# First layer of a four-block transformer kernel: wait for the first input alone, make the signs of three weights where they are used, put the bias chunks around the last root

## The chip, the cores and the metric

The kernel runs on one NeuronCore of a Trainium2 chip. The metric is device time in microseconds of one execution. The kernel before takes 2157.8 us (median of three runs).

The engines are called as the profile calls them: PE is TensorE (PEld its weight loads), DVE is VectorE, ACT is ScalarE, POOL is GpSimd, SP is SyncE, and a name with q behind it is the queue of an engine, from which it issues DMAs.

## The reference, cut to what matters

Four macaron blocks follow each other on x of 4 x 256 x 512 floats: half a feed-forward step, an attention, half a feed-forward step. The change lies in the first block, whose feed-forward step multiplies by matrices of signs:

```python
def conn_dense(kernel, x):
    w = jnp.where(kernel, 1.0, -1.0)
    return x @ w
def ei_dense(x, kernel, scale, p):          # p = 0.8: the first 410 inputs, then the rest
    xx = jnp.concatenate([x_exc, -p / (1.0 - p) * x_inh], axis=-1)
    return scale * conn_dense(kernel, xx)
h = s0 * conn_dense(k0, x)
h = jax.nn.relu(h) * 2.0
h = ei_dense(h, k1, s1, P)
h = jax.nn.relu(h) * 2.0
return ei_dense(h, k2, s2, P)
...
x = x + 0.5 * _L0_ffn_ref(_layernorm(x), k0, s0, k1, s1, k2, s2)
x = x + _L0_attn_ref(_layernorm(x), w_qkv, b_qkv, w_dense, b_dense)
x = x + 0.5 * _L0_ffn_ref(_layernorm(x), k0, s0, k1, s1, k2, s2)
x = x + 0.5 * _L1_ffn_ref(...)              # and so on through block 3
```

Two small things of other layers matter too: the attention of block 0 adds a bias to its projections, and the feed-forward step of block 2 adds a low-rank term only to the batches that a table of start indices selects.

## The kernel before, in words

**Layers.** `LAYERS` lists twelve layers: 0 is l0f (the sign layer), 1 is l0a (the attention of block 0), 2 is l0f again, 3 is l1f and so on. Each engine runs its own program through `layers(...)`, with a hook `pre(l)` ahead of layer l. The order of the work is written out by hand on each engine; engines meet by semaphores (`E.sig` and `E.need`, or `then_inc` and `wait_ge` on a named one). `E.link` makes the engine wait for its own instruction before the next.

**Precision.** Each matrix is split into a high and a low part, so a product takes several matmuls per tile. On DVE `ln_lo` (L1206) and `hidden` (L1255) make the low parts of activations, on POOL `split` (L653 the high part, L654 the low part) those of weights.

**Head of the program.** SP issues the four batches of x (512 KB each, L666), with the bytes of the three boolean matrices after the first (L668), then the weight chunks. POOL issues ten small loads (L705), makes `ident`, `identb` and `ones65`, waits for all ten loads, and fills `facs`, six columns of factors (2, -1, 4, -2 and two that depend on the row, L716 to L721); the signal `consts` comes behind that. DVE waits for all four batches of x, normalises batch 0 (`ln_rows`, L1185 to L1200), waits for `consts`, makes the signs of all three matrices from the bytes (L1623, 12 instructions, in `wA`), makes the low part of the transposed input (`ln_lo`, L1206), counts the start indices for block 2 (L1629 to L1633, 10 small instructions), and only then enters layer 0. PE waits for `consts`, transposes (L1646), waits for all three sign matrices (`wdq` of 3) and enters layer 0.

**Layer 0.** For each batch b of 4 the step is: `hidden(b,0)` (32 matmuls), the transposes of the next batch (L1668), `output(b-1)` (16 matmuls), `hidden(b,1)` (32 matmuls). The norm of batch b+1 goes round through four engines: DVE takes the moments (`moments`, L1230 to L1237, signal `mv`), POOL takes the inverse root with three Newton steps (`newton`, L761 to L768, signals `rn` and `rr`), ACT centres and scales (L926, L935), PE transposes. DVE also unpacks the codes of layer 3 in between (`unpack`, L1298 to L1320).

**POOL's own order.** Between the four roots of layer 0 POOL prepares the chunks of layer 1's weights, which SP has loaded into two slots of `stage`: chunks 0 to 4 behind root 0, 5 to 9 behind root 1, 10 to 12 behind root 2, none behind root 3. Chunks 10 to 12 are bias chunks (`prepare`, kind "bias", L733 to L736: seven instructions, all but one on a single row). Behind root 3 come the four causal masks (L774, L778), then the one bias chunk of layer 3 (`b1f`), then the dequantisation of layer 3's weights (L798 to L801), which runs far into layer 1. There PE transposes its four results (L1780) at fixed slots of the attention loop.

**Start of layer 1.** PE waits for the masks (`consts` of 2) and for all 13 chunks (`chunks_ready(pe, done["l0a"])`, in `pe_pre`), and DVE writes the pads (L533 to L537) when the last result of layer 0 is in x.

```python
for n in range(4):
    newton(0, n)
    if n == 3:
        causal_masks()
    straight("l0a", 5 * n, 5 * n + 5 if n < 3 else None)
straight("b1f")
```

## Time and profile before

| | |
|---|---|
| median of three runs | 2157.8 us (2152.89 to 2157.98) |
| the profiled execution's own time | 2153.86 us |
| its span, first to last instruction | 2152.1 us |
| PE busy | 1944.3 us, 90% of the span |
| DVE, ACT, POOL busy | 1285.7, 1035.7, 726.4 us |
| mean granted clock of PE | 0.933 |
| chain that ended last | PE 79%, DVE 6%, ACT 4%, issue 4%, POOL 3%, DMA 2% |
| layer 0 | from 0 to 113.4 us of the span |
| layer 1 | from 113.4 to 398.7 us |

Times in the text are microseconds from the start of the span. A row of the timeline gives the start, the duration, the engine, the line, the operation and its tiles, how many of them were merged, and in brackets the idle time before it and what ended it. The granted clock is the share of full speed that PE's clock was given in a stretch: 1.00 is 2.4 GHz and 0.50 is 1.2 GHz, the two levels.

### The profile page before, as it was taken

Reading aid. Unit: us, or ns where it says so; the run is one execution under the profiler, and the core shown is the slowest. Engines: PE = TensorE matmul, PEld = TensorE weight load, DVE = VectorE, ACT = ScalarE, POOL = GpSimd, SP = SyncE. Lnnn points to the kernel's source line nnn. Section 1 sums busy time; section 2 is a strip of 40 time slices with the busy share of each in tenths; the row PEclk is TensorE's granted clock in tenths of the full one; section 3 lists DMA queues with packets and bytes.
Section 4 is the critical chain, followed back from the end, with each engine's and each line's share of the span. In section 5 each row is a group of like instructions: output and inputs, shape, how many; then the busy total and the mean of one; then the engine's idle time right before and its main releaser. Section 6 shows DMA issues by size and latency. Waiting matters only on the chain.

```text
span 2152.1 us, 37541 instructions
## 1 busy us (share of the span) xinstructions
PE 1944.3 (90%) x14840; PEld 1545.1 (72%) x14840; DVE 1285.7 (60%) x2554; ACT 1035.7 (48%) x1847; POOL 726.4 (34%) x1038
## 2 busy tenths in 40 slices
PE   3678998799999999999999999878999969899987
PEld 3656665678787888788878887656777747777765
DVE  4676665365566666666666665465656624766753
ACT  2424444353656655665566555533455533244442
POOL 4899991452223222322232215265000225100001
PEclk9977987797999999999999999999999979899998
DMA  3100000110212111211121212011000111000001
GB/s 93 40 6 2 2 2 2 44 37 18 50 50 59 50 59 50 59 50 60 50 59 50 59 49 54 16 49 59 2 2 2 36 33 42 1 3 2 2 2 40
DMA packets 45677, 72.47 MB, mean 34 GB/s; under 512 B 4768, under 2 KB 14112, under 8 KB 45504
## 3 DMA queue, kind: packets, MB, share of 16 engines
q1 hardware_dynamic: 34480, 51.65, 8.1%
q10 hardware_dynamic: 10544, 17.83, 3.1%
q8 instruction: 119, 1.95, 0.4%
q0 software_dynamic: 480, 0.60, 0.1%
q14 instruction: 54, 0.44, 0.1%
HBM read 67.44 MB, written 2.23 MB: 32 GB/s over the span
## 4 chain that ended last, share of the span: by engine, by line
PE 79%; DVE 6%; ACT 4%; issue 4%; POOL 3%; DMA 2%; ACTq 1%; SPq 0%; DVEq 0%; POOLq 0%
PE PS L1652 50%; PE PS L1883 4%; PE PS L2004 4%; PE PS L1771 3%; PE PS L1845 3%; PE PS L1939 2%; PE PS L1827 2%; ACT fa L996 2%; PE PS L1865 2%; PE PS L1668 1%; ACTq L1049 1%; PE PS L2015 1%; PE PS L2018 1%; PE PS L2016 1%; PE PS L1793 1%
## 5 line engine op out<-in xcount | busy, mean ns | idle before, releaser
L1652 PE MATMUL PS<-wC,xT 128*128 128x256 f32 (+2 forms) x1776 | 302.2, 326 | 8.7 <-DVE xT L1430 4.5
L996 ACT ACTIVATE fa<-PS 128x384 f32<-128x384 f32 (+1 forms) x384 | 181.4, 527 | 230.4 <-PE PS L1848 227.4
L1652 PEld LDWEIGHTS PS<-wC,xT 128*128 128x128 f32 x1776 | 258.0, 198 | 34.6 <-issue 10.1
L1334 DVE TENSOR_REDUCE small<-PS 128x3 f32<-128x384 f32 (+1 forms) x384 | 213.3, 598 | 89.0 <-PE PS L1827 85.4
L653 POOL CAST wC<-stage 128x512 fp32r<-128x512 f32 x97 | 63.3, 652 | 411.3 <-PE PS L1652 237.4
L1652 PE MATMUL PS<-wC 128*128 128x512 f32 x768 | 192.5, 408 | 10.1 <-POOL wC L839 10.1
L1652 PEld LDWEIGHTS PS<-wC 128*128 128x128 f32 x768 | 146.4, 192 | 57.7 <-issue 20.8
L839 POOL TENSOR_TENSOR wC<-fa,wC 128x512 fp32r<-128x512 f32 x64 | 85.2, 1352 | 303.8 <-ACT wC L1117 303.7
L1652 PE MATMUL PS<-xT,wC 128*128 128x256 f32 x1152 | 151.0, 291 | 3.0 <-issue 3.0
L1652 PEld LDWEIGHTS PS<-xT,wC 128*128 128x128 f32 x1152 | 143.1, 194 | 10.4 <-issue 10.4
L1652 PE MATMUL PS<-rt,wC 128*128 128x256 f32 x1152 | 149.7, 289 | 0.0
L1652 PEld LDWEIGHTS PS<-rt,wC 128*128 128x128 f32 x1152 | 141.5, 192 | 7.6 <-issue 7.6
L761 POOL TENSOR_SCALAR small<-small 128x2 f32<-128x2 f32 x34 | 9.1, 268 | 398.4 <-DVE small L1237 362.3
L1652 PE MATMUL PS<-xT,wA 128*128 128x256 f32 x928 | 125.9, 293 | 6.8 <-issue 5.1
L654 POOL TENSOR_TENSOR wC<-stage,wC 128x512 fp32r<-128x512 f32 x97 | 127.3, 1313 | 7.9
L1652 PEld LDWEIGHTS PS<-xT,wA 128*128 128x128 f32 x928 | 117.0, 194 | 15.9 <-issue 14.3
L1771 PE MATMUL PS<-ident,fa 128*128 128x128 f32 x704 | 114.6, 312 | 15.3 <-DVE fa L1389 12.0
L800 POOL TENSOR_SCALAR dq<-dq,small 128x512 f32<-128x512 f32 x60 | 123.4, 2056 | 6.1
L1652 PE MATMUL PS<-rt,wA 128*128 128x256 f32 x832 | 115.8, 298 | 9.6 <-DVE rt L1255 9.6
L1570 DVE SCALAR_TENSOR_TENSOR fa<-PS,small,fa 128x128 f32<-128x128 f32 x384 | 102.3, 342 | 33.0 <-PE PS L2004 31.9
L1652 PEld LDWEIGHTS PS<-rt,wA 128*128 128x128 f32 x832 | 107.5, 199 | 18.9 <-DVE rt L1255 10.9
L1883 PE MATMUL PS<-fa 128*32 128x256 f32 (+1 forms) x1536 | 102.8, 392 | 19.3 <-ACT fa L996 17.8
(269 smaller groups left out, 3849.4 us busy)
## 6 DMA issues: line engine op xcount, KB each, us to landing
fa<-scratch_G ACTq DMA_DIRECT2D x66, 256.0 KB, 4.3
stage<-in_w_l1a_q SPq DMA_DIRECT2D x32, 256.0 KB, 3.2
stage<-in_w_l1a_g SPq DMA_DIRECT2D x32, 256.0 KB, 3.1
stage<-in_w_l1a_o SPq DMA_DIRECT2D x32, 256.0 KB, 2.9
stage<-in_w_l1a_kv SPq DMA_DIRECT2D x17, 256.0 KB, 3.2
stage<-in_w_l2a SPq DMA_DIRECT2D x12, 256.0 KB, 2.8
stage<-in_w_l3a SPq DMA_DIRECT2D x12, 256.0 KB, 2.8
x<-in_x SPq DMA_DIRECT2D x4, 512.0 KB, 10.7
```

The lines of the kernel that those rows point to most:

```text
L653: E.link(e.tensor_copy(hi, staged(slot, ch)))
L654: e.tensor_tensor(lo, staged(slot, ch), f32(hi), ALU.subtract).then_inc(wprep[slot], 1)
L800: E.link(pool.tensor_scalar(dqtmp, idx[:, ot, :], float(c), lut[:, ot, c:c + 1], ALU.is_equal, ALU.mult))
L839: E.sig(pool.tensor_tensor(fcol(1, c), lrs[:, c * 512:(c + 1) * 512], f32(fcol(0, c)), ALU.subtract), "fl")
L996: E.sig(act.activation(V.pt[:, 2 * (i % 2) + j, 0:cols], PS[:, j, 0:cols], ACT.Exp, scale=c["scale"]), "pt")
L1334: E.sig(dve.tensor_reduce(nm[:, o_ % 2, 0:n, h:h + 1].rearrange("p t h -> p (t h)"), PS[:, 2 + j, 0:384 if c["causal"] else 512].rearrange ...
L1570: ins = dve.scalar_tensor_tensor(lM[:, j * 512 + at:j * 512 + at + P], PS[:, bank, at:at + P], w, d, ALU.mult, ALU.mult)
L1652: ins = pe.matmul(dst, a, b_, start=(i == 0), stop=(i == len(terms) - 1), skip_group_check=True)
L1771: ins = pe.transpose(PS[:, bank, n * P:(n + 1) * P], stack[:, t, 2 * pair:2 * pair + 2, :].rearrange("p h c -> p (h c)"), ident)
L1845: pe.matmul(PS[:, j, 0:SEQ], V.kT[64 * j:64 * j + 49, o_, kp, 0:P], V.qT[64 * j:64 * j + 49, o_, pr, :], start=not c["causal"], stop=False ...
L1883: ins = pe.matmul(PS[VWIN * j:VWIN * (j + 1), 6, at + q0:at + SEQ], V.vflat[b % 2][:, w0:w0 + VWIN], V.pt[:, j, kt * SEQ:kt * SEQ + SEQ - ...
L2004: E.sig(pe.matmul(PS[:, bank, :].rearrange("p (h i) -> p h i", h=GH), lk[:, kt * P:(kt + 1) * P], q4[:, :, qt * P:(qt + 1) * P], start=Tru ...
```

## The change

DVE waits for the first batch of x alone (`x_first`), makes the signs of the first matrix with constants as factors, makes the low part of the input, waits for `facs` (now only the two row-dependent columns, with a signal of their own), makes the signs of the second matrix, waits for the other three batches, and enters layer 0. The signs of the third matrix are made in layer 0 behind the moments of its second `next_norm`, ahead of the first `unpack`. The count of start indices moves to `pre(2)`. POOL no longer copies `ident` to `identb`; ACT does. PE waits for each sign matrix ahead of its first product. POOL prepares chunk 10 behind root 2, and chunks 11 and 12 behind root 3 and the masks.

```diff
--- before.py
+++ after.py
@@ -239,7 +239,7 @@
             return ctx.enter_context(nc.sbuf_tensor(name, [parts, cols], dt))
 
         S = {n: sem("s_" + n) for n in [*INCS, *(
-            "x_in consts pads cload u8load l1load wload0 wload1 wprep0 wprep1 wdq wdqT wdqE idx dtr winS tri sp1 spa gin gmm gready gtT gstore osto "
+            "x_first x_in ident consts facs pads cload u8load l1load wload0 wload1 wprep0 wprep1 wdq wdqT wdqE idx dtr winS tri sp1 spa gin gmm gready gtT gstore osto "
             "poolc dvec actc pec").split()]}
         led = Ledger(INCS)
 
@@ -541,6 +541,12 @@
 
                     E.need_layer("res", 0)
                     softmax_pre(l)
+                if l == 2:
+                    E.link(dve.tensor_copy(lcnt[:, 0:4], lst.bitcast(I32)))
+                    for b in range(BATCH):
+                        E.link(dve.tensor_scalar(lcnt[:, 4:8], lcnt[:, 0:4], float(b), None, ALU.is_le))
+                        E.link(dve.tensor_reduce(lcnt[:, 8 + b:9 + b], lcnt[:, 4:8], AX.X, ALU.add))
+                    E.link(dve.tensor_scalar(lmask, lcnt[:, 8:12], rnum, None, ALU.is_equal))
                 if l == 3:
                     dve.wait_ge(S["l1load"], 48)
                     E.link(dve.tensor_copy(winh, winr))
@@ -663,7 +669,7 @@
         @block.sync
         def _(sp):
             for b in range(BATCH):
-                sp.dma_start(x[:, 2 * b:2 * b + 2, :], dram["x"][b].rearrange("(t p) d -> p t d", p=P)).then_inc(S["x_in"], 16)
+                sp.dma_start(x[:, 2 * b:2 * b + 2, :], dram["x"][b].rearrange("(t p) d -> p t d", p=P)).then_inc(S["x_in" if b else "x_first"], 16)
                 if b == 0:
                     sp.dma_start(fa[:, 2048:2048 + 3 * 512].bitcast(I32), dram["k_l0f"]).then_inc(S["u8load"], 16)
 
@@ -704,23 +710,18 @@
             for dst, src in loads:
                 pool.dma_start(dst, src).then_inc(S["cload"], 16)
             E.link(pool.memset(ident, 0.0))
-            E.link(pool.affine_select(out=ident, in_=ident, compare_op=ALU.not_equal, fill=1.0, base=0,
-                                      pattern=[[-1, P]], channel_multiplier=1))
-            E.link(pool.tensor_copy(identb, ident))
+            pool.affine_select(out=ident, in_=ident, compare_op=ALU.not_equal, fill=1.0, base=0,
+                               pattern=[[-1, P]], channel_multiplier=1).then_inc(S["ident"], 1)
             E.link(pool.memset(ones65, 0.0))
             for r in (0, 32, 64):
                 E.link(pool.memset(ones65[r:r + 1, :], 1.0))
+            pool.memset(epscol, EPS).then_inc(S["consts"], 1)
 
             pool.wait_ge(S["cload"], 16 * len(loads))
             E.link(pool.tensor_scalar(scl[:, 3:4], scl[:, 2:3], 0.5, None, ALU.mult))
-            E.link(pool.memset(facs[:, 0:1], 2.0))
-            E.link(pool.memset(facs[:, 1:2], -1.0))
-            E.link(pool.memset(facs[:, 2:3], 4.0))
-            E.link(pool.memset(facs[:, 3:4], -2.0))
             E.link(pool.tensor_scalar(facs[:, 4:5], rfac, 2.0, None, ALU.mult))
-            E.link(pool.tensor_scalar(facs[:, 5:6], rfac, -1.0, None, ALU.mult))
-            pool.memset(epscol, EPS).then_inc(S["consts"], 1)
-            pool.wait_ge(S["consts"], 1)
+            pool.tensor_scalar(facs[:, 5:6], rfac, -1.0, None, ALU.mult).then_inc(S["facs"], 1)
+            pool.wait_ge(S["facs"], 1)
             def prepare(ch, slot, landed, n):
 
                 _, kind, hi, lo = ch
@@ -785,7 +786,7 @@
                 newton(0, n)
                 if n == 3:
                     causal_masks()
-                straight("l0a", 5 * n, 5 * n + 5 if n < 3 else None)
+                straight("l0a", (0, 5, 10, 11)[n], (5, 10, 11, 13)[n])
             straight("b1f")
 
 
@@ -1168,9 +1169,12 @@
                 ln_hi(0)
 
 
+            act.wait_ge(S["ident"], 1)
+            act.activation(identb, ident, ACT.Copy)
             act.wait_ge(S["consts"], 1)
             E.to(None)
             ln_hi(0)
+            act.wait_ge(S["facs"], 1)
             layers(dict(l0f=l0f, ffn=ffn, softmax=softmax, l1a=l1a), pre=lambda l: None)
 
 
@@ -1265,6 +1269,8 @@
                     if b:
                         E.to(l, b - 1)
                         add_res(b - 1, (4, 5), scl[:, 3:4])
+                    if (l, b) == (0, 0):
+                        signs(2)
                     if l == 0:
                         unpack(2 * b)
                     hidden(b, 1)
@@ -1288,6 +1294,13 @@
                     if has_norm(l, b):
                         ln_lo((b + 1) % 2)
                     add_res(b, (2 * (b % 2), 2 * (b % 2) + 1), 0.5)
+
+            def signs(m):
+
+                for k in range(KT):
+                    by = (2.0, -1.0) if m == 0 else (4.0, -2.0) if (k + 1) * P <= EI else (facs[:, 4:5], facs[:, 5:6])
+                    ins = dve.tensor_scalar(w0f[m][:, k, :], kbytes[:, m, k, :], by[0], by[1], ALU.mult, ALU.add)
+                ins.then_inc(S["wdq"], 1)
 
             def unpack(part):
 
@@ -1612,25 +1625,14 @@
 
 
             E.to(None)
-            dve.wait_ge(S["x_in"], 16 * BATCH)
+            dve.wait_ge(S["x_first"], 16)
             ln_rows(0)
-
-            dve.wait_ge(S["consts"], 1)
             dve.wait_ge(S["u8load"], 16)
-            for m in range(3):
-                for k in range(KT):
-                    f = 0 if m == 0 else (2 if (k + 1) * P <= EI else 4)
-                    ins = dve.tensor_scalar(w0f[m][:, k, :], kbytes[:, m, k, :], facs[:, f:f + 1],
-                                            facs[:, f + 1:f + 2], ALU.mult, ALU.add)
-                    if k == KT - 1:
-                        ins.then_inc(S["wdq"], 1)
+            signs(0)
             ln_lo(0)
-
-            E.link(dve.tensor_copy(lcnt[:, 0:4], lst.bitcast(I32)))
-            for b in range(BATCH):
-                E.link(dve.tensor_scalar(lcnt[:, 4:8], lcnt[:, 0:4], float(b), None, ALU.is_le))
-                E.link(dve.tensor_reduce(lcnt[:, 8 + b:9 + b], lcnt[:, 4:8], AX.X, ALU.add))
-            E.link(dve.tensor_scalar(lmask, lcnt[:, 8:12], rnum, None, ALU.is_equal))
+            dve.wait_ge(S["facs"], 1)
+            signs(1)
+            dve.wait_ge(S["x_in"], 16 * (BATCH - 1))
             layers(dict(l0f=l0f, ffn=ffn, softmax=softmax, l1a=l1a), pre=dve_pre(E, dve))
 
 
@@ -1671,6 +1673,8 @@
             def l0f(l):
 
                 def hidden(b, m):
+                    if l == 0 and b == 0:
+                        pe.wait_ge(S["wdq"], m + 1)
                     E.to(l, b)
                     for ft in range(KT):
                         src = (lambda k, s: xT(b % 2, s)[:, k, :]) if m == 0 else (lambda k, s: hid[:, 0, s, k, :])
@@ -1681,6 +1685,8 @@
 
                 def output(b):
                     E.to(l, b)
+                    if l == 0 and b == 0:
+                        pe.wait_ge(S["wdq"], 3)
                     E.need("h2l", 2)
                     E.need("res", 0)
                     for t in range(TT):
@@ -2041,7 +2047,6 @@
             pe.wait_ge(S["consts"], 1)
             E.to(None)
             ln_T()
-            pe.wait_ge(S["wdq"], 3)
             layers(dict(l0f=l0f, ffn=ffn, softmax=softmax, l1a=l1a), pre=pe_pre(E, pe))
 
     led.check()
```

On POOL, around the last root of layer 0. Before (each L733 begins one bias chunk of seven instructions, L761 begins a root and L768 ends it, L774 is the first mask):

```order
86 L768 TENSOR_TENSOR small<-small 128x2
87 L733 CAST bias_attn<-stage 65x512
...
94 L733 CAST bias_attn<-stage 65x512
...
101 L733 CAST bias_attn<-stage 65x512
...
108 L761 TENSOR_SCALAR small<-small 128x2
...
120 L768 TENSOR_TENSOR small<-small 128x2
121 L774 MEMSET mask 128x128
...
129 L733 CAST bias_l1f<-stage 65x512
```

Now (the same instructions stand at L734, L762, L769 and L775):

```order
81 L769 TENSOR_TENSOR small<-small 128x2
82 L734 CAST bias_attn<-stage 65x512
...
89 L762 TENSOR_SCALAR small<-small 128x2
...
101 L769 TENSOR_TENSOR small<-small 128x2
102 L775 MEMSET mask 128x128
...
110 L734 CAST bias_attn<-stage 65x512
...
117 L734 CAST bias_attn<-stage 65x512
...
124 L734 CAST bias_l1f<-stage 65x512
```

Two bias chunks went from ahead of the last root to behind it and behind the masks, and the chunk of layer 3 follows them.

On DVE, from the normalised first batch to the moments of the second. Before (L1200 the normalised rows, L1623 the signs, L1206 the low part, L1629 to L1633 the count, L1230 the moments):

```order
15 L1200 TENSOR_SCALAR fa<-x,small 128x512 x2
16 L1623 TENSOR_SCALAR wA<-fa,small 128x512 x12
17 L1206 TENSOR_TENSOR xT<-PS,xT 128x4x128 x2
18 L1629 CAST small<-small 128x4
...
27 L1633 TENSOR_SCALAR small<-small 128x4
28 L1230 BN_STATS small<-x 128x6 x2
```

Now (L1302 is a sign instruction, L1311 the first instruction of `unpack`):

```order
15 L1204 TENSOR_SCALAR fa<-x,small 128x512 x2
16 L1302 TENSOR_SCALAR wA<-fa 128x512 x4
17 L1210 TENSOR_TENSOR xT<-PS,xT 128x4x128 x2
18 L1302 TENSOR_SCALAR wA<-fa 128x512 x3
19 L1302 TENSOR_SCALAR wA<-fa,small 128x512
20 L1234 BN_STATS small<-x 128x6 x2
...
30 L1302 TENSOR_SCALAR wA<-fa 128x512 x3
31 L1302 TENSOR_SCALAR wA<-fa,small 128x512
32 L1311 MEMSET dq 128x1
```

Of twelve sign instructions four stand ahead of the low part, four behind it, and four ahead of the first `unpack`; the count is gone from here.

On DVE at the start of layer 2, now (L545 to L549 is the count, L1234 the moments):

```order
335 L545 CAST small<-small 128x4
...
344 L549 TENSOR_SCALAR small<-small 128x4
345 L1234 BN_STATS small<-x 128x6 x2
```

The ten instructions of the count stand ahead of the first moments of layer 2, where nothing stood before.

## Rows read from the trace of the kernel before

**Rows 1.** Chain of waits (start, duration, what), 0 to 330 us
```profile
2.78 14.48 DMA x<-in_x
...
70.15 0.56 POOL bias_attn L733
...
113.44 6.48 PE PS L1652 x52
```

**Rows 2.** Timeline, head of the program
```profile
16.23 0.24 POOL L715 TENSOR_SCALAR small<-small 128x1 f32<-128x1 f32 x1 [7.22 <-DMA small<-in_scales]
...
17.28 1.29 DVE L1185 BATCH_NORM_STATS2 small<-x 128x6 f32<-128x512 f32 x2 [17.28 <-DMA x<-in_x]
...
22.18 5.57 DVE L1623 TENSOR_SCALAR wA<-fa,small 128x512 fp32r<-128x512 uint8 x12
...
27.65 1.29 DVE L1206 TENSOR_TENSOR xT<-PS,xT 128x512 fp32r<-128x512 f32 x2
28.85 0.17 DVE L1629 CAST small<-small 128x4 f32<-128x4 int32 x1
...
30.90 1.29 DVE L1230 BATCH_NORM_STATS2 small<-x 128x6 f32<-128x512 f32 x2
...
33.03 0.23 POOL L761 TENSOR_SCALAR small<-small 128x2 f32<-128x2 f32 x1 [15.20 <-DVE small L1237]
```

**Rows 3.** DMA issues, 0 to 1.2 us: count, KB each, us to landing
```profile
x<-in_x SPq DMA_DIRECT2D x1, 512.0 KB, 4.3
```

**Rows 4.** Timeline, DVE in batch 0 of layer 0
```profile
44.12 1.14 DVE L1236 TENSOR_SCALAR small<-small 128x2 f32<-128x2 f32 x1
...
51.88 0.69 DVE L1255 TENSOR_TENSOR rt<-fa,rt 128x512 fp32r<-128x512 f32 x1 [2.73 <-ACT rt L955]
```

**Rows 5.** Timeline, POOL from root 2 to the dequantisation
```profile
70.10 0.60 POOL L733 CAST bias_attn<-stage 65x512 bf16<-65x512 f32 x1
...
77.61 0.61 POOL L733 CAST bias_attn<-stage 65x512 bf16<-65x512 f32 x1
...
90.52 0.22 POOL L761 TENSOR_SCALAR small<-small 128x2 f32<-128x2 f32 x1
...
94.21 0.20 POOL L768 TENSOR_TENSOR small<-small 128x2 f32<-128x2 f32 x1
...
103.47 0.68 POOL L733 CAST bias_l1f<-stage 65x512 bf16<-65x512 f32 x1
...
111.05 2.02 POOL L798 TENSOR_SCALAR dq<-dq,small 128x512 f32<-128x512 f32 x1
```

**Rows 6.** Timeline, DVE and PE around the last root
```profile
80.19 0.17 DVE L1237 TENSOR_SCALAR small<-small 128x2 int32<-128x2 int32 x1
...
95.21 1.97 PE L1668 MATMUL PS<-ident,fa 128*128 128x128 f32 x8 [10.14 <-ACT fa L935]
```

**Rows 7.** Busy time by stretch: us, PE, PEld, DVE, ACT, POOL, PEclk, DMA, GB/s
```profile
96.00:98.00 2.00, 2.00 (x9) 1.80 (x8) 0.93 (x4) 2.00 (x5) 1.52 (x4) 0.50 0.00 0
...
108.40:112.50 4.10, 3.92 (x16) 2.93 (x16) 2.90 (x5) 0.00 (x0) 3.85 (x4) 1.00 0.10 26
```

**Rows 8.** Timeline, PE: third output of layer 0
```profile
96.83 5.66 PE L1652 MATMUL PS<-wA,rt 128*128 128x512 f32 x16
```

**Rows 9.** Timeline, start of layer 2
```profile
400.49 0.17 DVE L1237 TENSOR_SCALAR small<-small 128x2 int32<-128x2 int32 x1
...
401.00 0.30 POOL L761 TENSOR_SCALAR small<-small 128x2 f32<-128x2 f32 x1
```

**Rows 10.** Timeline, last dequantised tile and its use on PE
```profile
330.40 1.27 POOL L801 TENSOR_TENSOR dq<-dq 128x512 f32<-128x512 f32 x1
...
341.25 1.06 PE L1780 MATMUL PS<-ident,dq 128*128 128x128 f32 x4
```

**Rows 11.** Busy time by stretch, two stretches of layer 1
```profile
210.00:220.00 10.00, 10.00 (x114) 6.54 (x110) 4.93 (x11) 3.96 (x8) 9.45 (x7) 0.50 0.01 2
220.00:230.00 10.00, 9.62 (x138) 7.81 (x138) 5.88 (x11) 4.82 (x11) 9.49 (x6) 1.00 0.01 2
```

## The prediction, as it was put on record

> **What bounds the kernel now.** I began with the shares of the page: PE is busy 90% of the span, so a change that touches two small engines at the start can only win where PE stands idle. The chain of waits says where that is. Up to 17.28 us the chain is the transfer of the input [rows 1], then DVE work, and from 70 us on it runs through POOL's bias chunks [rows 1]. The timeline gives the two holes.
>
> The head: DVE starts at 17.28, when the last batch of x has landed. Twelve sign instructions take 5.57 us, the low part 1.2 us, the count of start indices runs from 28.85 to 30.90, and only then come the moments of batch 1 [rows 2]. POOL's first root starts at 33.03 [rows 2]. That root feeds ACT and PE, and PE's second product of layer 0 waits for it, not for the first one's end.
>
> The last root: behind root 2 POOL makes three bias chunks, 70.10 to 90.52, while the moments that root 3 needs are ready at 80.36 (80.19 and 0.17) [rows 5, 6]. PE sits idle for 10.14 us ahead of the transposes at 95.21 [rows 6]. That hole costs twice: PE's granted clock stands at 0.50 (1.2 GHz) behind it, and 16 matmuls of output(2) take 5.66 us, where the same count at 1.00 (2.4 GHz) takes 3.92 us [rows 7, 8].
>
> **The head, part by part.** The first batch of x lands 4.3 us after its issue at 0.8 [rows 3], at 5.1. Normalising takes 4.9 us (17.28 to 22.18 [rows 2]), so DVE is at 10.0; four signs at 5.57 / 12 = 0.464 us each make 11.9; the low part makes 13.2. PE's first product can start there, 15 us earlier, but this is not the gain, because the next thing on the path is the root of batch 1. DVE now waits for `facs`. That comes from POOL's three small instructions behind the ten loads, the first of which starts at 16.23 and takes 0.24 [rows 2]; with links, about 0.29 each, so 17.1. Four signs of the second matrix end at 19.0, the other batches of x are there since 17.28, and the moments of batch 1 start at 19.0 instead of 30.90: **11.9 us less**. Written the other way: the norm of batch 0 (4.9), eight signs (3.7), the low part (1.2) and the count (2.0) leave the path. It is a shift of everything behind it as long as POOL, ACT and PE keep their order. They do; I assume that the weight chunks, which SP loads ahead, are there as well (a late one would show as POOL waiting for a DMA). `identb` on ACT and four memsets off POOL cost nothing: ACT has no work until PE's first transposes.
>
> **The signs of the third matrix** now stand in batch 0 ahead of `unpack`: 4 x 0.464 = 1.9 us on DVE. The cover is 2.73 us of idle time ahead of the low part at 51.88 [rows 4], so free of contention they cost nothing. But DVE and POOL disturb each other here: the same 128x2 instruction that takes 0.17 takes 1.14 at 44.12 [rows 4], beside POOL's work on a weight chunk. I bound it by 0 and by two such delays less the slack, 2 x 1.0 - 0.8 = 1.2, and take **0.5 us more**, in the middle, since one of the chunk's instructions is certain to fall there.
> The Trainium skill (SBUF — State Buffer, Who interferes with whom) has a rule for this: a VectorE instruction in a two-port mode and a GpSimd instruction exclude each other for the whole of the one that came first. By that rule each sign instruction could wait for a whole POOL instruction, which lies at or above my upper bound; the sum would be about 1 us less gain. The row at 44.12 agrees with it.
>
> **The last root.** Counted in the times of before, so without the head's shift. Root 3 can start when one bias chunk is done (77.61) and the moments are there (80.36): at 80.4 instead of 90.52, 10.1 us earlier [rows 5, 6]. PE then comes out of hidden(3,0) at 85 without a hole, its clock stays up, and output(2) takes 3.9 instead of 5.7 us. Layer 0 would end 12 us earlier, at 101.4 instead of 113.44.
> But POOL's work for layer 1 has only changed its order. Root 3 takes 3.9 us (90.52 to 94.4) and ends at 84.3; the masks take 9.1 us (94.4 to 103.47) and end at 93.4; chunks 11 and 12 follow. Two chunks took 90.52 - 77.61 = 12.9 us, and one beside busy DVE took 7.5 (70.10 to 77.61; 103.47 to 110.93 likewise) [rows 5]. So they end between 93.4 + 12.9 = 106.3 and 93.4 + 15.0 = 108.4. I take 107.4, one of each kind. PE waits for all 13 chunks before layer 1, so layer 1 starts at 107.5: **6.0 us less**, and half of what the root gave is handed back as a new hole of about 6 us.
> Behind that hole PE starts layer 1 cold. Its first 52 matmuls took 6.48 us at full clock [rows 1, 7]. The cold stretch behind the 10 us hole cost 5.66 - 3.92 = 1.7 us on 16 matmuls and something on the transposes [rows 6 to 8]. I take **2.0 us more**, between 0 (the clock stays) and 3.2 (half the 6.48).
>
> **The count** moves ahead of the first moments of layer 2. There POOL's root starts at 401.00, 0.34 us after DVE was ready at 400.66 [rows 9]. Ten instructions of 2.05 us (28.85 to 30.90 [rows 2]) less 0.34: **1.7 us more**, and PE waits for that root. Bounds: 0, if PE's own products hide it, and 2.5.
>
> **The dequantisation** starts behind the chunk of layer 3, so relative to PE it comes later. Before: POOL from 111.05, PE from 113.44. Now: POOL from 107.4 + 7.4 = 114.8, PE from 107.5, cold 2. Its last tile ended at 331.67 and PE wanted it at 341.25 [rows 10], a margin of 9.6; POOL is now 3.8 later and PE 4.0 earlier in these times, so 1.8 us are left. Cost 0, but this is the next thing that is late.
>
> **Sum:** -11.9 + 0.5 - 6.0 + 2.0 + 1.7 = -13.7 us. Against the profiled execution (2153.86) this is 2140.2; against the median of the runs (2157.8) it is 2144.1. The runs of before spread over 5 us, so I take the middle, **2142 us**.
>
> **Rivals.**
> *The bias pair does not bind.* If layer 1 starts when layer 0 ends, the second part gives 12 us with no cold start: -11.9 - 12 + 2.2 = -21.7, about 2134. For it: PE's end is what the chain shows today. Against: POOL's sum of 3.9 + 9.1 + 12.9 us behind 80.4 can hardly shrink to end at 101.4. 8%.
> *The head gives less.* Everything hangs on the ten small loads: each microsecond that the last of them lands later than 16.2 is one lost, and a DVE that works from 5 us on is new beside POOL's issues (until 6.9) and beside the chunks. With 4 us lost in the two places together: -9.7, about 2146 to 2148. 15%.
> The Trainium skill (SBUF — State Buffer, SBUF: two separate sides) warns of such a thing: while VectorE is in a two-port mode, GpSimd cannot write the descriptors of its own DMAs. By it the loads could land up to a microsecond or two later; no row of before shows it, since DVE does nothing before 17.28.
> *The attention layer slows down (slower than before).* In layer 1 PE's granted clock moves between the levels: with 0.50 it did 114 matmuls in ten busy microseconds, with 1.00 138 in 9.6 [rows 11], so ten microseconds at the lower level do the work of about 8. The cold start and the later dequantisation change the phase of that. If some 80 us more of it ran at 0.50, at 0.2 us each layer 1 would be 17 us longer: +3, about 2161. It decides from about 65 more microseconds at the lower level. Against it: such stretches followed from the work's own density, which does not change. 4%; a part of it, which leaves 0 to 6 us of gain, 8%.
> *The change does not do what it says.* The early first input alone buys nothing, since the path goes through `facs` and the last batch of x at about the same time, 17.1 and 17.28. This is in the sum; the gain comes from the instructions that left the path.
>
> **How the numbers follow.** Forecast (gain of 10 to 18 us) 65%, first rival 8%, second 15%, third 4% slower and 8% partial. The range takes in the bounds: 2152.9 (the fastest run before) - 21.7 = **2131** below, and 2158.0 - 6 = **2152** above. 0.3% (6.5 us) is about what a measurement of this kernel can tell from no change; 2151.3 is that bound. Faster: 65 + 8 + 15 = 88%. Same: 9%, most of the partial case and the top of the third. Slower: 3%.
>
> **What would show it.** Right: moments of batch 1 near 19 us, first root near 21; PE's idle time of 10 us gone in batch 3 and a new one of 5 to 7 us ahead of layer 1, ended by POOL's last bias chunk; layer 1 from about 95.5 (113.44 - 11.9 + 0.5 - 6.0 = 96.0); L1780's last wait short; the first root of layer 2 about 1.7 us later behind the last result of layer 1. Wrong: `facs` after 18; a root in batches 1 or 2 that waits for DVE; no hole ahead of layer 1; a layer 1 that is not 285 us long (113.4 to 398.7) within 4 us.

## The result and the profile after

The changed kernel takes **2140.96 us** (median of 5 runs, 2135.84 to 2142.32), the kernel before 2153.19 us (5 runs, 2149.83 to 2157.98) beside it. The ratio is 0.9932, 95% interval [0.9912, 0.9953]. The profiled execution of the changed kernel took 2142.32 us, span 2140.6, 11.5 us less than that of before. The forecast was 2142 us for the time and 2140.2 for this execution.

In the timeline of the changed kernel the head reads as follows; these rows answer to [rows 2, 3].

```profile
4.64 1.29 DVE L1189 BATCH_NORM_STATS2 small<-x 128x6 f32<-128x512 f32 x2 [4.64 <-DMA x<-in_x]
...
9.60 1.43 DVE L1302 TENSOR_SCALAR wA<-fa 128x512 fp32r<-128x512 uint8 x4
...
16.04 0.23 POOL L721 TENSOR_SCALAR small<-small 128x1 f32<-128x1 f32 x1 [7.33 <-DMA small<-in_scales]
...
16.88 1.10 DVE L1302 TENSOR_SCALAR wA<-fa 128x512 fp32r<-128x512 uint8 x3 [4.21 <-POOL small L723]
17.89 0.54 DVE L1302 TENSOR_SCALAR wA<-fa,small 128x512 fp32r<-128x512 uint8 x1
18.35 1.28 DVE L1234 BATCH_NORM_STATS2 small<-x 128x6 f32<-128x512 f32 x2
...
20.48 0.23 POOL L762 TENSOR_SCALAR small<-small 128x2 f32<-128x2 f32 x1 [3.63 <-DVE small L1241]
```

DVE starts 12.6 us earlier, but then idles 4.21 us until POOL's factors (`facs`) are there: the small loads, not x, now set the head. The first root stands at 20.48 instead of 33.03.

From the last root to layer 1 (answers to [rows 5, 6, 8] and to the last row of [rows 1]):

```profile
67.32 0.17 DVE L1241 TENSOR_SCALAR small<-small 128x2 int32<-128x2 int32 x1
67.64 0.22 POOL L762 TENSOR_SCALAR small<-small 128x2 f32<-128x2 f32 x1 [2.77 <-issue]
...
73.21 1.27 PE L1670 MATMUL PS<-ident,fa 128*128 128x128 f32 x8 [0.82 <-ACT fa L936]
74.23 3.90 PE L1654 MATMUL PS<-wA,rt 128*128 128x512 f32 x16
...
81.34 0.61 POOL L734 CAST bias_attn<-stage 65x512 bf16<-65x512 f32 x1
...
88.55 0.61 POOL L734 CAST bias_attn<-stage 65x512 bf16<-65x512 f32 x1
...
94.89 0.61 POOL L734 CAST bias_l1f<-stage 65x512 bf16<-65x512 f32 x1
94.93 2.90 PE L1654 MATMUL PS<-wC,xT 128*128 128x256 f32 x12 [5.28 <-POOL bias_attn L737]
...
99.91 1.68 PE L1654 MATMUL PS<-wC,xT 128*128 128x256 f32 x12
...
101.32 2.02 POOL L799 TENSOR_SCALAR dq<-dq,small 128x512 f32<-128x512 f32 x1
```

The hole of 10.14 us ahead of the transposes is 0.82 us, and output(2) takes 3.90 us instead of 5.66. A new hole of 5.28 us stands ahead of layer 1, ended by POOL's last bias chunk; the first twelve matmuls behind it take 2.90 us, and twelve of the same at 99.91, five microseconds later, 1.68.

Later in the timeline, the last dequantised tile [rows 10] and the start of layer 2 [rows 9]:

```profile
319.17 1.26 POOL L802 TENSOR_TENSOR dq<-dq 128x512 f32<-128x512 f32 x1
...
320.58 0.68 PE L1786 MATMUL PS<-ident,dq 128*128 128x128 f32 x4 [2.96 <-POOL dq L802]
...
379.89 0.16 DVE L545 CAST small<-small 128x4 f32<-128x4 int32 x1
...
382.03 1.29 DVE L1234 BATCH_NORM_STATS2 small<-x 128x6 f32<-128x512 f32 x2
...
384.11 0.24 POOL L762 TENSOR_SCALAR small<-small 128x2 f32<-128x2 f32 x1 [1.84 <-DVE small L1241]
```

PE now waits 2.96 us for POOL's tile, a wait that before did not have. The chain of waits on the profile's page, as shares of the span, shows the same:

```profile
PE 72%; POOL 14%; issue 4%; DVE 4%; ACT 3%; DMA 2%; ACTq 1%; POOLq 0%; DVEq 0%
```

POOL had 3% of it before. The chain is followed back from that wait through the whole dequantisation.

**Where the time went** is read best from the lead: how much earlier an instruction starts in the changed execution than the same instruction does in that of before. Beside it stands a second profiled execution of the very same program, the run *twin* below.

| at (start in before) | after: lead, us | twin: lead, us |
|---|---|---|
| first root of layer 0 (33.03) | 12.55 | 12.43 |
| third root (65.87) | 12.27 | 12.03 |
| last root (90.52) | 22.88 | 22.62 |
| start of layer 1 (113.44) | 18.51 | 17.89 |
| last result of layer 1 (398.02) | 18.73 | 17.60 |
| first root of layer 2 (401.00) | 16.89 | 15.76 |
| last root ahead of layer 7's first batch (1474.57) | 18.19 | 16.52 |
| the next root (1766.31) | 11.72 | 15.85 |
| last root (2132.67) | 11.49 | 14.97 |

Up to layer 2 both tell the same story within 1.2 us. The step at layer 7 is another matter: one execution loses 6.5 us there and the other 0.7, with one program. The busy time by stretch shows it in PE's clock (us; PE, PEld, DVE, ACT, POOL with counts; granted clock; DMA share; GB/s). First the whole stretch between the two roots, then three windows in it. After:

```profile
1456.38:1754.59 298.21, 269.28 (x2153) 201.92 (x2151) 161.06 (x299) 131.25 (x256) 32.45 (x47) 0.93 0.06 17
...
1496.50:1501.50 5.00, 5.00 (x34) 4.61 (x34) 0.74 (x2) 1.09 (x2) 0.00 (x0) 0.79 0.00 0
1536.50:1541.50 5.00, 4.88 (x32) 3.09 (x32) 1.29 (x2) 2.13 (x5) 0.00 (x0) 0.50 0.02 5
1541.50:1546.50 5.00, 5.00 (x33) 3.92 (x36) 3.26 (x6) 1.68 (x3) 0.00 (x0) 0.51 0.00 0
```

The twin:

```profile
1458.05:1750.46 292.41, 264.21 (x2150) 198.34 (x2148) 160.57 (x298) 131.42 (x256) 32.43 (x46) 0.94 0.06 17
...
1496.50:1501.50 5.00, 5.00 (x43) 4.62 (x42) 2.49 (x7) 1.09 (x2) 0.00 (x0) 1.00 0.00 0
1536.50:1541.50 5.00, 5.00 (x40) 3.90 (x33) 2.72 (x5) 3.11 (x6) 0.00 (x0) 0.69 0.02 5
1541.50:1546.50 5.00, 4.88 (x52) 3.43 (x50) 4.23 (x8) 2.26 (x6) 0.00 (x0) 1.00 0.00 1
```

PE is busy for nearly all of these windows in both; at 1.2 GHz it gets through 32 or 33 matmuls in 5 us, at 2.4 GHz through 43 or 52. The whole stretch is 5.8 us longer in the first, and 5.1 of them are PE's busy time.

The other nine profiles below fall into the same two groups. Over this stretch root_only, head_only, head_again, b1f_late and masks_head lose 5.9 to 6.4 us against before; count_l1, wait12, b1f_late_alone and b1f_late_again lose 0.7 to 0.9. Each of the three chips that they ran on showed both.

### The profile page after: what moved, and what is told of

It is laid out like the page before. It is cut to its first block, busy times and chain, and to the rows that moved or that the text cites. A ratio compares the mean times of both kernels' runs of the same rounds, so it can differ in the third digit from the quotient of the medians.

```text
span 2140.6 us, 37537 instructions
## 1 busy us (share of the span) xinstructions
PE 1948.9 (91%) x14840; PEld 1549.3 (72%) x14840; DVE 1277.9 (60%) x2554; ACT 1036.4 (48%) x1848; POOL 725.0 (34%) x1033
## 4 chain that ended last, share of the span: by engine, by line
PE 72%; POOL 14%; issue 4%; DVE 4%; ACT 3%; DMA 2%; ACTq 1%; POOLq 0%; DVEq 0%
PE PS L1654 48%; POOL dq L801 6%; POOL dq L802 4%; PE PS L2010 4%; PE PS L1889 3%; PE PS L1945 2%; PE PS L1777 2%; PE PS L1851 2%; ACT fa L997 2%; PE PS L1833 2%; PE PS L1670 1%; PE PS L2022 1%; PE PS L2021 1%; PE PS L2024 1%; PE PS L1871 1%
## 5 line engine op out<-in xcount | busy, mean ns | idle before, releaser
L1654 PE MATMUL PS<-wC,xT 128*128 128x256 f32 (+2 forms) x1776 | 306.2, 328 | 12.2 <-POOL bias_attn L737 5.3
L1654 PE MATMUL PS<-wC 128*128 128x512 f32 x768 | 192.4, 407 | 10.1 <-POOL wC L840 10.1
L762 POOL TENSOR_SCALAR small<-small 128x2 f32<-128x2 f32 x34 | 7.6, 223 | 390.4 <-DVE small L1241 352.6
L1654 PEld LDWEIGHTS PS<-xT,wA 128*128 128x128 f32 x928 | 117.5, 195 | 12.3 <-issue 8.8
```

The lines of the kernel that those rows point to most:

```text
L1654: ins = pe.matmul(dst, a, b_, start=(i == 0), stop=(i == len(terms) - 1), skip_group_check=True)
```

## The experiments

There are ten runs, of seven further kernels and three repeats (twin, head_again, b1f_late_again). Each was timed against the kernel before on the same chip and profiled once. The first four in the table ran together on one chip, the next four on a second, the last two on a third, so a repeat other than twin is never on the chip of its first run. L2 root is the start of the first root of layer 2 in the profiled execution; the lead is against 401.00.

| kernel | median us | ratio to before | layer 1 starts | L2 root (lead) |
|---|---|---|---|---|
| twin | 2141.65 | 0.9953 [0.994, 0.9966] | 95.55 | 385.24 (15.8) |
| head_only | 2143.29 | 0.9962 [0.9949, 0.9976] | 101.89 | 381.79 (19.2) |
| root_only | 2148.16 | 0.9984 [0.9972, 0.9996] | 105.50 | 393.32 (7.7) |
| count_l1 | 2137.13 | 0.9932 [0.992, 0.9944] | 95.21 | 384.30 (16.7) |
| wait12 | 2141.1 | 0.995 [0.9931, 0.997] | 91.22 | 387.23 (13.8) |
| b1f_late_alone | 2138.07 | 0.9933 [0.9914, 0.9952] | 95.63 | 380.00 (21.0) |
| b1f_late | 2131.31 | 0.9908 [0.9889, 0.9926] | 89.06 | 377.70 (23.3) |
| masks_head | 2132.54 | 0.9902 [0.9881, 0.9923] | 92.27 | 377.30 (23.7) |
| head_again | 2143.08 | 0.9945 [0.9923, 0.9966] | 101.08 | 388.92 (12.1) |
| b1f_late_again | 2137.05 | 0.9919 [0.9898, 0.9941] | 88.93 | 374.81 (26.2) |

### The two halves apart, the count, and the same program again

*head_only* keeps the changed head and undoes the order of the bias chunks; *root_only* is the kernel before with the new order alone:

```diff
-                straight("l0a", (0, 5, 10, 11)[n], (5, 10, 11, 13)[n])
+                straight("l0a", (0, 5, 10, 13)[n], (5, 10, 13, 13)[n])
```
```diff
-                straight("l0a", 5 * n, 5 * n + 5 if n < 3 else None)
+                straight("l0a", (0, 5, 10, 11)[n], (5, 10, 11, 13)[n])
```

> The changed kernel with the three bias chunks back ahead of the last root (chunks 10 to 12 behind root 2, none behind root 3); the head, the signs and the count as changed. My theory (the two parts add, and the head is worth what left DVE's path): first root near 20.5 us, last root at 53.6 + 24.7 = 78.3, PE idle about 10 us in batch 3 again, layer 1 from 113.4 - 12.3 = 101.1, no wait for the dequantisation (its margin was 9.6 us before), first root of layer 2 about 10.5 us earlier than before. Time about 10.5 us under before, ratio 0.995. Rival (the head only moves the wait into the chunks, POOL being the bound from the start): layer 1 from 107 or later, ratio 0.998 or more.

> The kernel before with one thing changed: chunk 10 behind root 2, chunks 11 and 12 behind root 3 and the masks. My theory: last root at 80.4 instead of 90.52, PE's hole of 10 us gone, a new one of 5 to 6 us ahead of layer 1, which starts at 107.4 (6.0 us earlier) and cold; then PE waits 2 to 3 us for the last dequantised tile. Time 5 to 6 us under before, ratio 0.9973. Rival (the handed-back part is larger: cold start and dequantisation eat the gain): layer 2 starts within 3 us of before, ratio 0.9985 to 1.0.

Measured: head_only has the first root at 20.11, the last at 77.62 (lead 12.9) and no hole ahead of layer 1. root_only has the last root at 78.18 (lead 12.3, of which 0.8 are an x that landed earlier in this execution), layer 1 at 105.50, and both new waits:

```profile
105.50 2.90 PE L1652 MATMUL PS<-wC,xT 128*128 128x256 f32 x12 [5.28 <-POOL bias_attn L736]
...
331.73 1.08 PE L1780 MATMUL PS<-ident,dq 128*128 128x128 f32 x4 [0.75 <-POOL dq L801]
```

The hole and the cold start belong to the chunks' order, and so does the wait for the tile, though here it is 0.75 us where 2 to 3 were expected. In the medians the order alone is worth 3.0 us (2151.15 to 2148.16), the head alone 7.9 (10.6 when it was run again). For the order 5 to 6 were expected; its ratio, 0.9984, is nearer to the one that the rival gave, while the lead at layer 2, 7.7 us, is not.
The profiled execution of head_only led by 19.2 us at layer 2, which the head cannot explain; head_again, further down, was made for that.

*count_l1* takes the count off the start of layer 2 and puts it behind the pads of layer 1, where DVE waits anyway (with the line gone, the count falls under the `if l == 1:` above it):

```diff
                     E.need_layer("res", 0)
                     softmax_pre(l)
-                if l == 2:
                     E.link(dve.tensor_copy(lcnt[:, 0:4], lst.bitcast(I32)))
```

> The changed kernel with the count of start indices not at the start of layer 2 but at the start of layer 1, behind the pads, where DVE waits for PE, which waits for POOL's bias chunks. My theory: the count's 2 us vanish in that hole; the root of layer 2 comes 2.3 us behind the last result of layer 1 instead of 4.1; 1.8 us under the changed kernel, 14.8 + 1.8 under before by the ratio (0.9932 - 0.0008 = 0.9924). Rival (PE's clock behind the shorter hole gives it back): the same time as the changed kernel within 1 us although the root is earlier.

Its lead is 16.70 at the last result of layer 1 and 16.70 at the root of layer 2: the 1.84 us (18.73 to 16.89) that the changed kernel loses between these two are gone. That settles the count's price. The median is 4.5 us below the twin's, more than the count can give; the rest is taken for scatter between executions (below), which this run does not show. In its profile PE did not wait for the last dequantised tile either: POOL had it ready at 321.90, and PE came at 324.53.

*twin* is the changed kernel, unedited.

> The changed kernel once more, nothing altered, for one question: its profiled execution was 18.5 us ahead of before from 430 us to 1474 us and only 11.5 us ahead from 1608 us on; the loss fell in the first batch of layer 7, in stretches where the granted clock was 0.50. My theory: that is the luck of one execution, and this profile shows a lead at 1474 us and one at 1608 us that differ by another amount (0 to 3 us, or a gain). Rival: the change shifts something for layer 7 (a weight chunk, a slot), and the same 7 us are lost at the same place again.

It gave 2141.65 us, and the table of leads above.

### What binds behind the last root

*wait12* lets PE start layer 1 on 12 of the 13 chunks and wait for the last one, the bias of the output projection, ahead of its first use:

```diff
-                    chunks_ready(pe, done[WREADY[l]])
+                    chunks_ready(pe, done[WREADY[l]] - (1 if l == 1 else 0))
...
+                    if LAYERS[l] == "l0a" and (b, t) == (0, 0):
+                        chunks_ready(pe, done["l0a"])
```

> The changed kernel, but PE waits for 12 chunks ahead of layer 1 and for the 13th (whose columns only the output projection reads) ahead of the first output. My theory (the dequantisation on POOL is now the next bound): layer 1 starts at 90.5, when layer 0 ends, 4.4 us earlier; but POOL's own order is untouched, so the last dequantised tile is ready at 320.4 as before and PE's wait for it grows from 3.0 to 7 to 9 us; layer 2 starts when it did in the changed kernel, within 1 us, and the time is that of the changed kernel within 2 us. Rival (the hole ahead of layer 1 is a cost of its own): layer 2 starts 4 to 6 us earlier, and the time is 4 to 6 us lower.

The timeline of wait12:

```profile
91.22 1.67 PE L1654 MATMUL PS<-wC,xT 128*128 128x256 f32 x12 [1.05 <-DVE x L1221]
...
323.72 1.09 PE L1786 MATMUL PS<-ident,dq 128*128 128x128 f32 x4 [6.58 <-POOL dq L802]
```

The hole is gone and PE starts warm, 3.7 us earlier than in the changed kernel and 4.3 earlier than in the twin. At the dequantised tile it waits 6.58 us instead of 2.96 and 3.33. By POOL's times the twin is the nearer of the two:

```profile
323.13 1.26 POOL L802 TENSOR_TENSOR dq<-dq 128x512 f32<-128x512 f32 x1
324.54 1.09 PE L1786 MATMUL PS<-ident,dq 128*128 128x128 f32 x4 [3.33 <-POOL dq L802]
```

Against it PE reaches the tile 4.1 us earlier (317.14 against 321.21), and the tile is ready only 0.8 us earlier (323.57 against 324.39). Against the changed kernel's own profile the account is another: PE reaches the tile only 0.5 us earlier, and the tile is 3.1 us later. Layer 2 starts at 387.23, 3.1 us later than in the changed kernel and 2.0 later than in the twin, where the same start within 1 us was expected; the rival's 4 to 6 us of gain are out. The time is the changed kernel's. So an earlier start of layer 1 bought nothing here, since PE then waited for POOL's tile.

*b1f_late_alone* takes the bias chunk of layer 3 from ahead of the dequantisation to behind it, and leaves the hole; *b1f_late* is this and wait12 together:

```diff
-            straight("b1f")
             ...
+            straight("b1f")
+
             E.need_layer("res", 1)
```

> The changed kernel with the bias chunk of layer 3 prepared behind the dequantisation instead of ahead of it (POOL idles there for 60 us). My theory: the dequantisation starts at 94.9 instead of 101.3, its last tile is ready at about 314, PE's wait of 3.0 us for it is gone and the hole ahead of layer 1 stays; layer 2 starts 3 us earlier than in the changed kernel. Rival (the wait for the tile only took the place of a wait that would come anyway): layer 2 starts where it did.

> Both edits together: PE waits for 12 chunks ahead of layer 1, and the bias chunk of layer 3 comes behind the dequantisation. My theory: layer 1 starts at 90.5, the last tile is ready at about 314 and PE waits for it 1 to 3 us; layer 2 starts about 6 us earlier than in the changed kernel. If the two causes were one and the same, this would be no better than the edit of the bias chunk alone (3 us).

First b1f_late_alone, then b1f_late:

```profile
313.74 1.27 POOL L800 TENSOR_TENSOR dq<-dq 128x512 f32<-128x512 f32 x1
...
317.65 1.06 PE L1786 MATMUL PS<-ident,dq 128*128 128x128 f32 x4
```
```profile
89.06 1.66 PE L1654 MATMUL PS<-wC,xT 128*128 128x256 f32 x12 [1.05 <-DVE x L1221]
...
313.49 1.27 POOL L800 TENSOR_TENSOR dq<-dq 128x512 f32<-128x512 f32 x1
...
315.94 1.06 PE L1786 MATMUL PS<-ident,dq 128*128 128x128 f32 x4
```

In b1f_late_alone PE takes the tile at 317.65 with no wait, and layer 2 starts at 380.00, 4.1 us earlier than in the changed kernel. In b1f_late PE starts layer 1 at 89.06 and doesn't wait for the tile either; layer 2 starts 6.4 us earlier. Not all of that is the edits': wait12 has the same order of work up to layer 1 and starts it at 91.22. Ahead of it the 16 matmuls of the last output of layer 0 took 5.41 us there and 3.92 in b1f_late, which is a difference of PE's clock.

In the medians of these runs wait12 gives 0.995 (the twin 0.9953), b1f_late_alone 0.9933 and both edits 0.9908. That is what two separate causes would give, and b1f_late's interval lies clear of wait12's. It is not shown beyond that: the interval of b1f_late_alone overlaps with both, the repeat of b1f_late (0.9919, below) overlaps with wait12's, and the changed kernel itself gave 0.9932 in the result and 0.9953 as the twin.

*masks_head* is b1f_late with the causal masks built in the head, where POOL idles 7.33 us, and the count in batch 1 of layer 0:

```diff
+            pool.wait_ge(S["consts"], 1)
+            causal_masks()
+            pool.wait_ge(S["consts"], 2)
...
-                if n == 3:
-                    causal_masks()
```

> Both edits, and in addition the four causal masks made at the head, where POOL waits for its loads from 8.7 to 16.0 us, and the count of start indices in batch 1 of layer 0, where DVE idles 4.0 us ahead of its low part at 56.5. My theory: masks without contention take 7.9 us, so the row factors come 0.6 us later; POOL ends chunk 12 at about 86, before layer 0 ends; layer 1 starts at 91 with PE warm; the dequantisation starts at 86, so no wait for its tiles; the root of layer 2 comes 2.3 us behind layer 1's end. Layer 2's first root at about 374 instead of 384, time 9 to 11 us under the changed kernel. Rival (PE's granted clock in layer 1 gives the lead back, since layer 1 lasted 285 us in both kernels with different idle time): root of layer 2 not before 379.

POOL's dequantisation ends at 309.05, 8.2 us ahead of PE's use of it at 317.24, and nothing comes of it: 0.9902 against 0.9908, no difference that these intervals show. The masks made the factors later (POOL's first row at 16.91 instead of 16.04), and layer 1 starts at 92.27, 3.2 us later than in b1f_late; 1.6 of these are the last output of layer 0 again, at 5.54 us. Its layer 2 was expected at 374 and stood at 377.30. Slack beyond the last wait bought nothing here, though the later start keeps this from being a clean test of it.

### Two kernels again

> The same kernel as head_only, whose profiled execution had a layer 1 of 275.8 us at a granted clock of 0.84, where before, the change and its repeat have 285.1 to 285.6 us at 0.79 to 0.81. Theory: the length of layer 1 is set by the phase of PE's clock and differs between executions of one program, so this one comes out near 285 us (280 to 290), the lead of the first root of layer 2 near 11 us instead of 19.2, and the time within 2143 +- 2 us as before. Rival: with the three chunks ahead of the last root, layer 1 starts at a time at which it runs warmer, so the 275.8 us repeats within 2 us and the lead is 19 again; then the bias chunks behind the last root cost 9 us of layer 1, and that is where the root's gain went.

Layer 1 by stretch, same columns as above; first head_only, then head_again:

```profile
101.89:377.66 275.77, 232.66 (x2832) 169.16 (x2832) 170.80 (x350) 109.00 (x256) 204.36 (x123) 0.84 0.01 2
```
```profile
101.08:384.78 283.70, 242.86 (x2832) 176.37 (x2832) 170.00 (x350) 109.75 (x256) 204.78 (x123) 0.81 0.01 2
```

The same 2832 matmuls took 232.7 and 242.9 us of PE. The 275.8 us did not repeat, so the rival falls: layer 1 differs by 8 us with one program, and the granted clock with it. The two executions were on different chips, so they do not tell a chip from an execution; but the six times of head_again, all on one chip, spread over 13.9 us too. The head gives 12.1 us at layer 2 (388.92) in this profile, as its root says. With this value the halves make 12.1 + 7.7 = 19.8 at layer 2, against 16.9 and 15.8 of the whole. The 2.96 and 3.33 us for which the whole waits at the tile (root_only 0.75) and the 0.8 us of root_only's earlier x would be most of the difference; with a clock that moves layer 1 by 8 us this is a fit, not a proof.

> The same kernel as b1f_late, which took 2131.31 us with layer 1 from 89.06 us and 284.5 us long, the last dequantised tile not waited for and the first root of layer 2 at 377.70. Theory: start of layer 1 (89 us, no hole) and the missing wait repeat within 1 us, since they hang on the order of POOL's work; the root of layer 2 lies at 374 to 382, by the clock's phase; time 2131 to 2137. Rival: the 6 us of lead over the change were one lucky execution, and the time is that of the change, 2141 +- 2, with a root of layer 2 at 383 or later.

The start of layer 1 repeats (88.93), and the lead is larger, 26.2. That it repeats is in part luck: the last output of layer 0 was at full clock in both profiles (3.92 and 3.94 us), in wait12 it was not. And the missing wait did not repeat. The timeline of b1f_late_again:

```profile
312.78 1.26 POOL L800 TENSOR_TENSOR dq<-dq 128x512 f32<-128x512 f32 x1
...
314.19 1.04 PE L1786 MATMUL PS<-ident,dq 128*128 128x128 f32 x4 [3.15 <-POOL dq L800]
```

POOL ends at 314.04, 0.7 us ahead of b1f_late; PE, whose layer 1 ran at a clock of 0.83, was there at 311.04, 4.9 us ahead of b1f_late. So whether PE waits for that tile depends on the clock of the execution as much as on POOL. Its time, 2137.05, lies at the edge of what was expected (2131 to 2137).

## Why the prediction came out as it did

The time fell inside the forecast and most steps held, but one missed. That the forecast of the profiled execution came within 2.2 us (2140.2 against 2142.3, a gain of 13.7 against 11.5) is luck: two things cancelled that were not in the sum, a layer 1 at a higher clock and a loss in layer 7.

**The head: right.** Forecast 11.9 us less, measured 12.55 at the first root. Two sizes were off: the sign instructions with constants as factors take less than the mean of 0.464 us that was carried over (1.43 us for four), and `facs` came at 16.85 instead of 17.1. The small loads landed at 16.04, so the second rival (the head gives less) did not happen. DVE worked from 4.64 on while POOL issued them until 6.9, and they landed no later than before. The rule that was named there (the Trainium skill, SBUF — State Buffer, SBUF: two separate sides) holds for VectorE in a two-port mode; up to 6.9 DVE ran statistics and 128x2 instructions, and its first TENSOR_SCALAR on 128x512 stands at 8.69. So the trace shows no delay, but it is hardly a test of that rule. The weight chunks kept pace: POOL waits 0.83 and 0.81 us for one at 28.52 and 33.39, as it did before for the same two (0.91 and 0.76), and the lead between the first and the third root shrinks by 0.28 only.

**The signs of the third matrix: right in sign, less in size.** That 0.28 us is the net loss of the stretch they stand in, where 0.5 was taken and 0 was the lower bound; no run moves the signs alone. The disturbance is there, but small:

```profile
32.71 1.09 DVE L1302 TENSOR_SCALAR wA<-fa 128x512 fp32r<-128x512 uint8 x3
33.39 0.88 POOL L659 CAST wC<-stage 128x512 fp32r<-128x512 f32 x1 [0.81 <-DMA stage<-in_w_l0a]
33.72 0.83 DVE L1302 TENSOR_SCALAR wA<-fa,small 128x512 fp32r<-128x512 uint8 x1
```

The fourth takes 0.83 us where its like in the head takes 0.54, and POOL's cast beside them 0.88, where such a cast takes 0.61 alone. By the rule of whole exclusion (the Trainium skill, SBUF — State Buffer, Who interferes with whom) each of the four could have waited for a whole POOL instruction, of up to 1.28 us here; the rows show a delay on one of them, of 0.3 us.

**The last root: right.** The lead grows by 10.6 us (forecast 10.1), output(2) takes 3.90 (3.9), the last two chunks take 13.55 us from 81.34 (14.0), the hole is 5.28 (about 6), and layer 1 starts 18.5 us earlier (17.4). DVE's first rope instruction of layer 1, the first to read PE's results, leads by 16.6, so the cold start costs 1.9 (2.0). Before, then after:

```profile
116.83 0.69 DVE L1376 TENSOR_TENSOR fa<-PS,ropes 128x512 f32<-128x512 f32 x1
```
```profile
100.19 0.69 DVE L1389 TENSOR_TENSOR fa<-PS,ropes 128x512 f32<-128x512 f32 x1 [6.06 <-PE PS L1654]
```

wait12 confirms both: without the hole PE starts warm.

**The dequantisation: missed.** The step read "1.8 us are left. Cost 0". Measured was a wait of 2.96 us in the result and 3.33 in the twin, and none, with 2.6 us to spare, in count_l1, whose POOL order is the same. POOL came better than forecast: its last instruction ends 11.2 us earlier than before, where the step's terms make 7.6 (11.4 of the head and the signs less 3.8). PE came earlier still: it arrived 23.6 us earlier (341.25 to 317.62), where they make 15.4 (11.4 and 4.0). Of these 23.6 us it had 16.6 behind the cold start; the other 7.0 came in the 220 us up to the tile, where the granted clock was 0.83 instead of 0.79 and PE's busy time 188.4 us instead of 195.6. The step took the distance from the start of layer 1 to PE's use of the tile as fixed at its value of before, 227.8 us. It was 222.7 in the result, 225.7 in the twin, 229.3 in count_l1, and 219.5 and 225.7 in the two profiles of head_only's kernel. A margin of 1.8 us is less than that spread. Set against the twin, wait12 shows that the wait binds: 4.1 us of earlier arrival turned into 3.3 us of longer wait and an end of layer 1 that is not earlier. The sum did not show the miss: layer 1 was 285.05 us long against 285.27, since a faster PE is what made the wait.

**The count: right.** 1.84 us (1.7), and count_l1 takes it away.

**The sum.** Up to layer 2 the profiled execution led by 16.9 us and from layer 3 by 18.5, where 13.7 were forecast. Head, last root and signs were somewhat better than taken, by 1.1 us together. Another 2.1 came within layer 1, behind the cold start (a lead of 16.6 to 18.7), and no term held them: that is the higher clock up to the tile (7.0), less the wait there (3.0) and a lower clock behind it (1.9; 0.74 instead of 0.78). The last 1.5 came within layer 2; root_only, with the layer 2 of before, gains 1.3 there as well, so it is hardly the change's. Then the execution lost 6.5 us in layer 7, which no step held. That loss is not the change's: the twin lost 0.7, b1f_late 5.9 and b1f_late_again 0.85. So 11.5 us is a lead of 18 with an unlucky layer 7, and of the 18 about 15 are in the terms of the sum. The medians, 12.2 us in the result and 9.5 beside the twin, are of several executions each; which of them had which layer 7 is not known, on the side of before either.

**Rivals.** That the bias pair does not bind is refuted by the 5.28 us. The slowing attention layer did not come, but the clock it spoke of is the largest thing in these traces: one program's layer 1 took 275.8 and 283.7 us. (In that rival 80 us at 0.2 us each make 16, not 17.) What was said against it, that the slow stretches follow from the work's own density, which does not change, does not hold: the work was the same in these two. The half that gives most back is the order of the chunks: made alone, its lead is 12.3 us at the last root and 7.7 at layer 2, with 0.8 of the earlier x in each. Hole and cold start take more than that difference (12.3 to 6.2 at DVE's first rope instruction), and layer 1 gives 1.5 back. The median shows 3.0; its profiled execution is one of those that lost 6.4 us in layer 7, and how the rest of its runs fared there is not known.

What stays open: which of the two outcomes layer 7 takes, and why layer 1 varies. The runs show that it is not the program; for layer 7 it is not the chip alone either, since each of three chips showed both outcomes, and for layer 1 the chip is not excluded.

## What to carry to other kernels

When an engine's work is only put in another order, follow it to the last consumer: POOL's two chunks behind the root cost half of the root's gain at layer 1 and a wait 220 us later. Removing PE's new wait at the start (wait12) gave nothing by itself. The thing to try with it was another item that could go behind the deadline (b1f_late_alone 0.9933; both edits together 0.9908 and 0.9919 of the time before).
A margin of a few microseconds between two engines, one of which has a changing clock, is no margin: compare it with how much the stretch varies between executions. So follow an edit stage by stage against two profiles of the kernel that it is compared with: wait12 reads one way against the changed kernel's and another way against the twin's. And a difference of 5 us between two single profiles proves nothing until one program has been profiled twice.

## What the runs showed of the hardware that was not expected

- One program, two profiles: layer 1 took 275.8 us at a mean granted clock of 0.84 and 283.7 us at 0.81; the stretch of layer 7 cost 0.7 or 6.5 us against before, with 0.50, 0.51 and 0.79 instead of 0.69 and 1.00 twice in its windows. The spreads of 4 to 14 us between runs of one kernel are of that size.
- Behind an idle PE of 2.15 to 2.49 us the clock fell in some executions and not in others. PE idles that long ahead of the last output of layer 0. Behind it the 16 matmuls took 3.92 to 3.94 us in before, head_again and both profiles of b1f_late, and 5.28 to 5.55 us in after, twin, count_l1, root_only, wait12 and b1f_late_alone. In after the granted clock was 1.00 from 84.1 to 85 and 0.50 from 86 to 88.
- In a row, a sign instruction (128x512, uint8 to fp32r) takes 0.36 us with constants as factors (1.43 us for four), and 0.46 us with factors from columns (5.57 us for twelve, before). The 0.54 us of a single one is no measure of that, as it overlaps with the next: the moments start 0.46 behind it.
- ScalarE's table load (1.28 us) ran at 0.86 us in the changed kernel, whose first ACTIVATE is the copy of `ident`; before, it stood at 23.13 behind PE's transposes, and DVE's signs, until 27.65, covered it. Whether the new first ACTIVATE is the reason was not tested. At its old place it would have made DVE's low part at 11.19 later by about its length (an estimate), which the 4.21 us of idle DVE behind it would have covered too.
- Behind an idle PE of 5.28 us the granted clock was 0.50 from 95 to 99 us and 0.98 from 99 to 103:

```profile
95.00:99.00 4.00, 4.00 (x19) 3.91 (x20) 0.00 (x0) 0.00 (x0) 3.71 (x5) 0.50 0.27 66
99.00:103.00 4.00, 4.00 (x35) 3.87 (x34) 2.32 (x4) 0.36 (x1) 3.75 (x4) 0.98 0.14 32
```
